# A CIN recommendation tower on one core: chunk 0's field rows turned and stored in two parts, rotations in three loads, chunk 2's rotations placed before chunk 1's last broadcasts

## The diff under test

Five things are altered.

1. Chunk 0's rows are turned and stored in two parts. A semaphore `gathered_first` counts the first 8 of chunk 0's gathers; the first transpose waits for these alone, and for the second PE waits for the other two and writes to `z[1]` rather than to `z[2]`. ACT copies each part as it comes. SP stores part 0 after the first copy, then two of part 1's four DMAs; ACT stores the other two.
2. On ACT the rounding of layer 0's split weights comes before the dense copy, and the long rounding of the other weights (L539) comes behind chunk 0's copies and stores.
3. The filler at the start grows from 11 to 14 matmuls, and PE starts it when `xt_ready` is 2 and the whole weights have landed, before it waits for the split weights' low parts. Chunk 0 of layer 0 uses `TAKEN[0]` = (1, 0, 2, 3) like the other chunks, and DVE makes the low part of its group 0 behind group 1's products.
4. The rotations of every chunk come in three loads (2, 2 and 3 tiles) instead of two (2 and 5), each with a semaphore.
5. SP issues chunk 1's last two broadcast sections (four of its seven DMAs) behind chunk 2's store and rotations rather than before them.

```diff
-FIRST_ROWS, FIRST_KEPT = 11, 2
+FIRST_ROWS, FIRST_KEPT = 14, 2
+        def gathered_to(c):
+            return (c // 2 + 1) * 16 * GATHERS - (0 if c % 2 else 16 * PART // DIM)
...
             def store_issue(c):
-                sp.wait_ge(xt_ready, 2 * (c + 1))
+                sp.wait_ge(xt_ready, 2 * c + (2 if c else 1))
                 store_rows(sp, c, 0)
                 if c:
                     store_rows(sp, c, 1)
+                else:
+                    sp.wait_ge(xt_ready, 2)
+                    store_rows(sp, c, 1, range(2))
...
-                for first, last, arrived in ((0, GT, rot_first), (GT, T0, rot_rest)):
+                for first, last, arrived in ((0, GT, rot_in[0]), (GT, 2 * GT, rot_in[1]), (2 * GT, T0, rot_in[2])):
...
             load_rotations(1)
-            load_broadcasts(1)
+            load_broadcasts(1, range(SECTIONS - 2))
             store(2)
             load_rotations(2)
+            load_broadcasts(1, range(SECTIONS - 2, SECTIONS))
...
             def turned(c):
-                act.wait_ge(transposed, c + 1)
+                act.wait_ge(transposed, 2 * c + (2 if c else 1))
...
                 act.activation(xt[:, 0, :], turn[:, 0:PART], ACT.Copy).then_inc(xt_ready, 1)
+                if c == 0:
+                    act.wait_ge(transposed, 2)
+                    turn = z[1]
                 act.activation(xt[0:rest, 1, :], turn[0:rest, PART:2 * PART], ACT.Copy).then_inc(xt_ready, 1)
...
             act.wait_ge(small_in, 48)
+            act.wait_ge(w0_ready, 2)
+            act.activation(w_high[0:ROWS0, 0:P0, :], to_split[0:ROWS0, 0:P0, :], ACT.Copy).then_inc(w_high_ready, 1)
             act.wait_ge(dense_t, 1)
             act.activation(dense_parts[:, :], dense_bank[0:DENSE_ROWS, :], ACT.Copy).then_inc(dense_high, 1)
-            act.wait_ge(w0_ready, 2)
-            act.activation(w_high[0:ROWS0, 0:P0, :], to_split[0:ROWS0, 0:P0, :], ACT.Copy).then_inc(w_high_ready, 1)
+
+            turned(0)
+            act.wait_ge(xt_ready, 2)
+            store_rows(act, 0, 1, range(2, BY))
             act.wait_ge(split_in, 16)
             act.activation(w_high[:, P0:PARTS, :], to_split[:, P0:PARTS, :], ACT.Copy).then_inc(w_high_ready, 1)
-
-            turned(0)
-            act.wait_ge(xt_ready, 2)
-            store_rows(act, 0, 1)
...
                 for g in range(G0):
-                    if g == 1:
-                        dve.wait_ge(rot_rest, (c + 1) * 16)
+                    if g < len(rot_in):
+                        dve.wait_ge(rot_in[g], (c + 1) * 16)
...
-                    lows(LAG if c else -1)
+                    lows(LAG if c else 1)
...
             def transposes(c):
-                pe.wait_ge(gathered[c % 2], (c // 2 + 1) * 16 * GATHERS)
                 if c:
+                    pe.wait_ge(gathered[c % 2], gathered_to(c))
                     pe.wait_ge(xt_ready, 2 * c)
+                else:
+                    pe.wait_ge(gathered_first, 16 * PART // DIM)
...
-                nc.tensor.transpose(turn[:, 0:PART], emb[c % 2][:, 0:PART], ident[:, :])
+                nc.tensor.transpose(turn[:, 0:PART], emb[c % 2][:, 0:PART], ident[:, :]).then_inc(transposed, 1)
                 rest = GATHERS * DIM - PART
+                if c == 0:
+                    pe.wait_ge(gathered[0], gathered_to(0))
+                    turn = z[1]
...
             transposes(0)
+            pe.wait_ge(xt_ready, 2)
+            pe.wait_ge(w12_in, 32)
+            keep_busy(FIRST_ROWS)
             pe.wait_ge(w0_ready, 2)
-            pe.wait_ge(w12_in, 32)
             pe.wait_ge(w_low_ready, 2)
             pe.wait_ge(dense_ready, 1)
-            keep_busy(FIRST_ROWS)
```

More of the change, by code:

```diff
@@ L45 @@
 TAKEN = {0: (1, 0, 2, 3), 1: (0, 2, 1, 3, 4, 5, 6, 9, 7, 8), 2: (1, 0, 2, 4, 3, 5, 8, 9, 7, 6)}
-TAKEN_FIRST = (0, 1, 2, 3)
 WHOLE_SLOTS = 4
@@ L61 @@
 DENSE_ROWS = DENSE_AT[-1] + DENSE
-def taken(layer, c):
-    return TAKEN[layer] if layer or c else TAKEN_FIRST
 def tiles_of(layer, g):
@@ L173, in tower @@
         gathered = [sem(f"gathered{n}") for n in range(2)]
+        gathered_first = sem("gathered_first")
         transposed = sem("transposed")
@@ L178, in tower @@
         left_ready = sem("left_ready")
-        rot_first = sem("rot_first")
-        rot_rest = sem("rot_rest")
+        rot_in = [sem(f"rot_in{n}") for n in range(3)]
         bc_in = [[sem(f"bc_in{b}_{n}") for n in range(SECTIONS)] for b in range(2)]
@@ L248, in layer0_read, with store_rows @@
             multiplied(engine, 0, c, G0 - 1)
-        def store_rows(queue, c, part):
+        def store_rows(queue, c, part, pieces=range(BY)):
             at, turns, again = c * CHUNK_ROWS, GATHERS * N, FIELDS * N
             first, width = (0, PART) if part == 0 else (PART // DIM, (GATHERS - PART // DIM) * DIM)
-            for f in range(BY):
+            for f in pieces:
                 if part and f == BY - 1:
@@ L353, in gather @@
                 if c >= 2:
-                    pool.wait_ge(transposed, c - 1)
+                    pool.wait_ge(transposed, 2 * (c - 1))
                 for j in columns:
+                    landed = gathered_first if c == 0 and j < PART // DIM else gathered[c % 2]
                     pool.indirect_dma_start(emb[c % 2][:, j * DIM:(j + 1) * DIM], None, A["tables"],
-                                            bass.IndirectOffsetOnAxis(rows_all[:, c, j:j + 1], 0)).then_inc(gathered[c % 2], 16)
+                                            bass.IndirectOffsetOnAxis(rows_all[:, c, j:j + 1], 0)).then_inc(landed, 16)
             def stack_part(layer, c):
@@ L677, in layer0 @@
                 left = left0 if c else rep
-                dve.wait_ge(rot_first, (c + 1) * 16)
                 for g in range(G0):
-                    if g == 1:
-                        dve.wait_ge(rot_rest, (c + 1) * 16)
+                    if g < len(rot_in):
+                        dve.wait_ge(rot_in[g], (c + 1) * 16)
                     tiles = tiles_of(0, g)
@@ L740, in split_group @@
                     n, out_z = PART_AT[layer, t], z[layer][:, :]
-                    first = t == GT * taken(layer, c)[0]
+                    first = t == GT * TAKEN[layer][0]
                     nc.tensor.matmul(out_z, w_high[0:m, n, :], high[kind][0:m, k % slots, u], start=first, stop=False)
@@ L752, in whole_group @@
                     ins = nc.tensor.matmul(z[layer][:, :], w[layer][0:m, WHOLE_AT[layer, t], :], whole[0:m, k % WHOLE_SLOTS, u],
-                                           start=(t == GT * taken(layer, c)[0]), stop=(layer == 0 and t == T0 - 1))
+                                           start=(t == GT * TAKEN[layer][0]), stop=(layer == 0 and t == T0 - 1))
                 ins.then_inc(whole_free, 1)
@@ L775, in one_layer @@
                     pe.wait_ge(xt_ready, 2 * min(CHUNKS, c + 4) if c else 6)
-                for g in taken(layer, c):
+                for g in TAKEN[layer]:
                     if KIND[layer][g] == "w":
```

## The computation

```python
e = stack([tbl_f[ids[:, f]] for f in range(39)], axis=1)        # [512, 39, 16]
x0, xk, direct = e, e, []
for i, (W, b) in enumerate([(w0, b0), (w1, b1), (w2, b2)]):       # W: [39, K, 128]
    z = relu(einsum('bhd,bkd,hks->bsd', x0, xk, W) + b[None, :, None])
    if i < 2: xk = z[:, :64]; direct.append(z[:, 64:])
    else:     direct.append(z)
z = concat(direct, axis=1).sum(-1)                                # [512, 256]
h = maximum(concat([z, dense_ctx], 1) @ W_top1 + b_top1, 0)
h = maximum(h @ W_top2 + b_top2, 0)
y = h @ W_top3                                                    # [512, 1]
```

## The kernel as it stood

| | us |
|---|---|
| median of three runs | 646.49 (644.68 to 647.30) |
| profiled execution, its own time | 644.98 |
| its span in the trace | 643.0 |
| PE busy | 605.2 (94%) |
| DVE busy | 567.9 (88%) |
| POOL busy | 483.9 (75%) |
| ACT busy | 330.6 (51%) |

### Its profile

One profiled execution on the slowest core, in us unless ns is written; L12 is line 12 of the kernel. 1 busy time (PEld: TensorE's weight loads), 2 busy tenths in 40 slices (PEclk: granted clock), 3 DMA queues, 4 the chain that ended last, 5 costly groups with the idle time before them and its releaser, 6 DMA issues.

```text
span 643.0 us, 6491 instructions
## 1 busy us (share of the span) xinstructions
PE 605.2 (94%) x2038; PEld 379.2 (59%) x2038; DVE 567.9 (88%) x534; ACT 330.6 (51%) x411; POOL 483.9 (75%) x424
## 2 busy tenths in 40 slices
PE   0498969999999999999999999999999999999998
PEld 0145645665666666666656666666666565666563
DVE  0259959999999999999999999999999999989850
ACT  0324625564646465564647464655646474645432
POOL 6778537898888888888888888888888665575740
PEclk9999979999999999999999999999999999999999
DMA  9599969494858768493958577684939484360200
GB/s 197 124 347 286 284 171 376 112 357 113 291 174 230 254 180 306 110 355 67 344 127 297 169 241 242 178 308 110 348 74 351 116 291 166 112 215 1 71 1 0
DMA packets 125792, 130.13 MB, mean 202 GB/s; under 512 B 60734, under 2 KB 67406, under 8 KB 125759
## 3 DMA queue, kind: packets, MB, share of 16 engines
q1 hardware_dynamic: 116783, 128.23, 62.5%
q0 software_dynamic: 5120, 1.32, 2.1%
q10 hardware_dynamic: 3856, 0.18, 0.5%
HBM read 123.31 MB, written 6.39 MB: 202 GB/s over the span
## 4 chain that ended last, share of the span: by engine, by line
PE 82%; SPq 4%; DVE 4%; DMA 3%; POOL 2%; ACT 2%; issue 2%; ACTq 0%; DVEq 0%
PE z L752 35%; PE z L742 13%; PE z L744 13%; PE z L743 13%; PE z L765 2%; DMA logits<-in_dense_ctx 2%; SPq L257 2%; SPq L306 2%; POOL low_g L367 1%; DVE whole L670 1%; DMA rot<-fields 1%; PE z L829 1%; PE z L759 1%; PE z L760 1%; DVE low_v L638 1%
## 5 line engine op out<-in xcount | busy, mean ns | idle before, releaser
L752 PE MATMUL z<-whole,w 128*128 128x512 f32 (+2 forms) x608 | 283.9, 597 | 6.6 <-DVE whole L670 5.9
L367 POOL TENSOR_TENSOR low_g<-raw,high_g 128x1024 fp32r<-128x1024 f32 x96 | 229.2, 2389 | 79.3 <-ACT high_g L489 78.8
L356 POOL DMA_INDIRECT emb<-in_tables,ids_all x160 | 156.5, 978 | 35.7 <-issue 29.3
L752 PEld LDWEIGHTS z<-whole,w 128*128 128x128 f32 (+2 forms) x608 | 113.5, 190 | 105.7 <-issue 90.0
L489 ACT ACTIVATE high_v<-raw_bank 128x1024 fp32r<-128x1024 f32 (+1 forms) x112 | 114.6, 1024 | 104.2 <-DVE raw_bank L657 103.6
L670 DVE TENSOR_TENSOR whole<-bc,xk 128x1024 f32<-128x1024 f32 (+1 forms) x128 | 137.9, 1078 | 7.8 <-ACT xk L500 5.8
L638 DVE TENSOR_TENSOR low_v<-raw_bank,high_v 128x1024 fp32r<-128x1024 f32 (+1 forms) x112 | 136.1, 1216 | 4.9 <-ACT high_v L489 4.9
L489 ACT ACTIVATE high_g<-raw 128x1024 fp32r<-128x1024 f32 x96 | 101.5, 1057 | 75.4 <-DVE raw L663 59.9
L742 PE MATMUL z<-high_v,w_high 128*128 128x512 f32 (+1 forms) x224 | 126.9, 567 | 1.9 <-DVE low_v L638 1.9
L657 DVE TENSOR_TENSOR raw_bank<-bc,xk 128x1024 f32<-128x1024 f32 x96 | 117.5, 1224 | 4.2 <-ACT xk L500 1.4
L663 DVE TENSOR_TENSOR raw<-bc,xk 128x1024 f32<-128x1024 f32 x96 | 116.4, 1212 | 0.0
(11 more groups left out here) (70 smaller groups left out, 403.9 us busy)
## 6 DMA issues: line engine op xcount, KB each, us to landing
bc<-fields SPq DMA_DIRECT2D x64, 1024.0 KB, 7.6
rot<-fields SPq DMA_DIRECT2D x16, 1280.0 KB, 7.2
bc<-fields SPq DMA_DIRECT2D x16, 768.0 KB, 5.1
rot<-fields SPq DMA_DIRECT2D x16, 512.0 KB, 3.9
fields<-xt SPq DMA_DIRECT2D x64, 80.0 KB, 2.2
bc<-fields SPq DMA_DIRECT2D x32, 128.0 KB, 6.2
rep<-fields SPq DMA_DIRECT2D x48, 80.0 KB
emb<-in_tables,ids_all POOLq DMA_INDIRECT x160, 5.0
```

The source lines that it names most:

```text
L356: pool.indirect_dma_start(emb[c % 2][:, j * DIM:(j + 1) * DIM], None, A["tables"], bass.IndirectOffsetOnAxis(rows_all[:, c, j:j + 1], 0)). ...
L367: pool.tensor_tensor(low["g"][0:m, k % PART_SLOTS["g"]], raw[0:m, k % RAW_SLOTS], high["g"][0:m, k % PART_SLOTS["g"]], ALU.subtract).then_ ...
L752: ins = nc.tensor.matmul(z[layer][:, :], w[layer][0:m, WHOLE_AT[layer, t], :], whole[0:m, k % WHOLE_SLOTS, u], start=(t == GT * taken(laye ...
```

## A guess before measuring

PE, busy at full clock from 112 to 605 us, was taken as the bound, so only earlier stalls could be won: 1.5 us (front) plus 6.9 us (gap at step (0,2)) gave 8.4 us off 646.49, 638.1 us; range 635.0 to 642.5 us.

## Measured

New time over old: 0.9888, so faster.

| | before | changed |
|---|---|---|
| median, us | 646.89 (644.68 to 647.68, 4 runs) | 638.86 (638.58 to 639.57, 4 runs) |
| ratio to before | 1 | 0.9888, 95% interval 0.9873 to 0.9904 |
| profiled execution, its own time | 644.98 | 639.57 |
| its span | 643.0 | 637.2 |

The change takes 8.0 us off by the medians and 7.2 us by the ratio (0.0112 of 646.9; 6.2 to 8.2). 638.1 us and a gain of 8.4 us were forecast. In the two profiled executions it is 5.8 us between the spans and 5.4 us between the times; the other three executions of the changed kernel had spans of 636.2 to 636.5 us, so the one with the trace is the longest of the four.

What follows compares the result with a forecast made beforehand.

Steps and rivals of the forecast that it cites:

- the front: Start through step (1,0): layer 0 ends 3.3 us earlier, POOL's gather list takes part back, 1.5 us is left.
- Where to look: Before 112 us, where PE stands; afterwards PE is busy at full clock, so earlier gains come through to the end undiminished.
- The gap at (0,2): Step (0,2): with 2 MB moved from ahead of chunk 2's stores, DVE's waits for rotations of 4.74 and 2.14 us go: 6.9 us.
- The eighth gather at 17.3 us: Chunk 0's start: the eighth gather lands at 17.3 us, making `rep` 2.7 us earlier, or 0.6 if that gather is late.
- The filler, to 34.8 us: PE's start: 28 passes from 20.5 us end at 34.8 us (34.2 to 36), before at 38.17 us.
- POOL's end: End of POOL's 34 gathers before its first low part in step (1,0): 50.3 us, within 47.9 to 51.5 us.
- PE's wait, forecast at 3.4 us: Step (1,0), group 3: PE stands some 3.4 us for POOL's first low part, before 0.75 us.
- Rival (a): Clock falls in step (1,0)'s new 3.4 us wait, PE 2.3 us late: front -0.5, sum 6.4, 640.1 us; chance 0.25.
- The forecast case: Whole kernel: 1.5 us from the front and 6.9 us at step (0,2), 8.4 us in all, 638.1 us; chance 0.45.
- PE's wait of 1.0 us at the low part: At 112.34 us in the kernel before: PE's wait for POOL's low part grows from 0.5 to 1.0 us.
- (c): Rival: reordering fails, chunk 2's stores still take 12 us; gap stays (645.0 us) or half stays (about 641.5); chance 0.14.
- (d): Rival, slower: the stall moves on to chunk 3, whose held stores make rotations late, 6 us lost; chance 0.03.

Runs made afterwards that it cites:

- r0: The changed kernel run and profiled once more, unaltered, on another chip: 638.43 us, ratio 0.988 to the kernel before.
- e9: The changed kernel with PE's first turn of chunk 0 waiting for all ten gathers instead of the first eight: 638.77 us, ratio 0.9898.
- e8: The kernel before with SP's new order and three rotation loads instead of two, nothing else: 639.07 us, ratio 0.9907.
- e1: The kernel before with SP's new order alone (chunk 2's store and rotations ahead of chunk 1's last two broadcast sections): 640.66 us, ratio 0.9918.
- e2: The changed kernel with SP's old order for chunk 1's broadcasts and chunk 2's store: 642.62 us, ratio 0.9955.
- e3: The changed kernel with POOL's first low part placed ahead of chunk 3's gathers: 636.40 us, ratio 0.9854.
- e4: The changed kernel without DVE's long subtraction for the weights' low parts (one tile of 27 made, the rest zeros): 636.01 us, ratio 0.9848.

## Review

### Why the prediction was right, and where it was not

Two rows of every trace tell where the time was won: the last matmul of step (1,0), and the matmul behind PE's last early wait for a low part, at 112.34 us in the kernel before. How much earlier the first comes is what the front gave; what the second gained beyond that was won at the gap of step (0,2).

| | (1,0) ends | front | low part | moved by | gap |
|---|---|---|---|---|---|
| before | 64.43 | | 112.34 | | |
| forecast | | 1.5 | | 8.4 | 6.9 |
| changed | 65.21 | -0.8 | 106.03 | 6.3 | 7.1 |
| r0, changed again | 63.83 | 0.6 | 104.64 | 7.7 | 7.1 |
| e9, all gathers first | 64.53 | -0.1 | 105.33 | 7.0 | 7.1 |
| e8, order and three loads | 64.01 | 0.4 | 104.81 | 7.5 | 7.1 |
| e1, order alone | 64.12 | 0.3 | 106.35 | 6.0 | 5.7 |
| e2, old order | 64.26 | 0.2 | 109.36 | 3.0 | 2.8 |
| e3, low part first | 60.85 | 3.6 | 102.77 | 9.6 | 6.0 |

- **Where to look: right.** Of the 6.3 us by which the last early wait moved, 5.8 us reach the end of the span; 0.26 us of the rest is a wait for chunk 4's last gather at 114 us.
- **The gap at (0,2), 6.9 us: right in mechanism and, with 7.1 us, in size.** The stores' issue fell to 4.14 us (forecast 4.4), both waits of DVE went, PE's gap and the half clock with them. The moved broadcasts were late for nobody. But one reason for the size was not mine. I had costed the third load as one SP issue and given it no gain here, and had put 2.5 to 3 us of earlier queue down to the front. e1 shows that without the third load 1.0 us of DVE's wait stays and the gap gives 5.7 us; e8 reaches 7.1 us without the front.
- **The eighth gather at 17.3 us: wrong.** The two turns began at 19.19 and 19.54 us, close to the other end of my bounds. For that case I had named 0.6 us for `rep`; it came 2.2 us earlier (24.86 against 27.02). ACT copies at once instead of behind its 2.96 us rounding, which I had taken in for part 1: before, the copy was at 21.75 us, 2.0 us after the turn; now it is at 19.70 us. And `rep` follows the end of the last store's issue by 1.6 us (23.29 to 24.86 us), where I had carried over the 2.7 us of the kernel before.
- **The filler, to 34.8 us: nearly right** (33.95, just below my 34.2 to 36; 35.18 in r0). I had put 2.3 us of it down to half clock. The start of the filler does run at half pace, but the granted clock reads 1.00 there, in this window of the kernel before as in those around it, so that this was the clock is not shown:

```profile
28.00:29.00 1.00, 1.00 (x2) 0.34 (x1) 0.00 (x0) 0.00 (x0) 0.89 (x1) 1.00 0.64 172
```

- **The front, 1.5 us: the mechanism right (POOL's list takes it back), the size wrong.** In the four traces with the front and POOL's list as it was (the changed kernel, r0, e9, e2) it gave -0.8 to 0.6 us, in the mean nothing, and e1 and e8 show 0.3 and 0.4 us without it. I let POOL's end stand at 50.3 us; the low part started at 51.4 us, of which 0.9 us is the moved subtraction, which costs POOL 3.3 instead of 2.4 us. It lay within my bounds of 47.9 to 51.5 us; in r0 it was 50.0. PE's wait, forecast at 3.4 us, was 5.34 and in r0 2.71. Behind that wait came the clock's 1.3 us.
- **Rival (a), the clock, happened** in both traces of the changed kernel, and in e9 and e2. I had it cost 2.3 us, with 4.7 us of work at half pace; it was 1.3 us with 3.4 us of such work. The first trace gave the front -0.8 us (I had named -0.5) and the wait at the low part moved by 6.3 us (6.4); in r0 the same row moved by 7.7 us.
- **The total is nearer than its parts, and part of that is luck.** The forecast case, with 1.5 us from the front and a full clock in step (1,0), did not occur in any trace. The gain is 8.0 us by the medians but 7.2 us by the ratio, and the ratios of both sets allow 6.2 to 9.5 us. I also took the gain off the median, 646.49, while the traced execution of before was a fast one of its kind (644.98), and left out the 0.4 us outside the span.
- **PE's wait of 1.0 us at the low part: 0.83.** A further small one I had not named: chunk 4's gather, 0.26 us, and 0.89 in e1.
- **Rivals (c) and (d): neither.** Chunk 3's stores are issued in 4.14 us from 87.07 us, and no wait for `rot` follows in step (0,3).
- **The rule of the Trainium skill (SBUF — State Buffer, Who interferes with whom)**, by whose inference on descriptor generation the slow gather would not hang on the subtraction: e4 decides against it, 0.94 instead of 4.21 us.

### What to carry to other kernels

When a queue is served in order, ask what lies ahead of the transfer that is needed next: moving 2 MB that were not needed before step (1,1) behind a store was most of this change's worth (5.3 of 7.2 to 7.7 us). A start that is made faster on three engines is worth only what the slowest fixed list lets through; find that list (here POOL's 34 gathers) before costing the start, and move the needed item ahead in it. And split a load at the boundary of its first consumer: that was worth 1.4 us at the gap (7.1 against 5.7 us), less the 0.4 us outside the span.

### What the runs showed of the hardware

- A DVE operation with both inputs in SBUF holds the issue of an indirect DMA on POOL that begins while it runs: 0.94 us becomes 3.33 and 4.21 us beside the 3.62 us subtraction, and 0.94 again without it. In the traces the held issue ends 0.8 us after the DVE operation (26.39 and 25.57 us before, 28.66 and 27.85 us in the changed kernel). A shorter operation does the same: the product of `rot` and `rep` from 29.70 us makes the gather at 30.22 us take 1.52 us. A gather already under way is not held (21.81 us in the kernel before, 0.94 us, with the subtraction from 21.95 us), nor was one that began 0.04 us after the operation (e4, 30.71 and 30.67 us). Operations with one input in PSUM don't do it; in the changed kernel the gathers from 41 to 51 us take 0.94 or 0.95 us beside a DVE that is hardly idle, mostly multiplying `bc` with `xk`, which lies in PSUM.
- PE's clock fell from 2.4 to 1.2 GHz inside waits of 5.34 us (some 1.9 us into it), 4.86 us (2.8 us into it) and, in e2, 3.29 us (2.0 us into it). In r0 and e9 it fell only after waits of 2.71 and 4.42 us were over, when PE was already working again. Waits of 1.13 us (e2), 1.26 us (e4) and 1.40 us (e8) did not bring it down. The cost of a wait is thus not only its length: some 1.3 us came on top in r0.
